# Reciprocals of the softmax spread by TensorE from a repeated column, in an eight-core scan and transformer kernel

**Profile.** How to read it: one execution, slowest core, us unless ns; L and a number is a source line. 1 busy time by engine, 2 the same in 40 slices (tenths; PEclk the granted TensorE clock), 3 DMA queues, 4 the chain that set the end, 5 groups by cost and what they waited for, 6 DMA issues and landing times. The chain is left out here.

```text
span 1325.8 us, 25460 instructions; the slowest of 8 cores (1318.3 to 1325.8 us)
## 1 busy us (share of the span) xinstructions
PE 1236.9 (93%) x8118; PEld 829.3 (63%) x8118; DVE 862.1 (65%) x2266; ACT 874.5 (66%) x2229; POOL 176.0 (13%) x223
## 2 busy tenths in 40 slices
PE   8888999999999889999999989899999999887997
PEld 4665556566568756656566767565565668664656
DVE  6687778666536778776655466777666545646744
ACT  4655778766754578777767446787767674546754
POOL 3343000002002310000110132000001102410002
PEclk9898999999999999999999999999999999989998
DMA  5004213012001112242110011122411100015100
GB/s 164 2 1 130 60 48 79 21 35 63 17 19 45 31 47 59 61 113 68 30 47 27 23 39 38 47 53 73 123 37 37 45 27 27 24 28 140 44 5 4
DMA packets 52687, 65.68 MB, mean 50 GB/s; under 512 B 9808, under 2 KB 33616, under 8 KB 52560
## 3 DMA queue, kind: packets, MB, share of 16 engines
q1 hardware_dynamic: 51024, 60.92, 17.5%
q0 software_dynamic: 1536, 3.15, 0.8%
HBM read 30.28 MB, written 5.70 MB: 27 GB/s over the span
## 5 line engine op out<-in xcount | busy, mean ns | idle before, releaser
L1902 DVE CUSTOM_DVE_ANT_0 ps_s<-ps_s,masks 128x1024 f32<-128x1024 f32 (+7 forms) x416 | 321.5, 783 | 154.6 <-PE ps_s L2425 152.3
L1410 ACT ACTIVATE arena<-ps_t 128x512 f32<-128x512 f32 (+3 forms) x624 | 291.0, 505 | 154.0 <-PE ps_t L2456 149.8
L1433 ACT ACTIVATE arena<-ps_s,negmax 128x1024 f32<-128x1024 f32 (+7 forms) x416 | 317.5, 763 | 65.1 <-DVE negmax L1902 61.1
L2456 PEld LDWEIGHTS ps_t<-ident,arena 128*128 128x128 f32 x1920 | 208.6, 141 | 199.6 <-issue 168.0
L2456 PE MATMUL ps_t<-ident,arena 128*128 128x128 f32 x1920 | 297.6, 284 | 8.8 <-ACT arena L1410 5.8
L2425 PE MATMUL ps_s<-keys,queries 64*128 64x512 f32 (+5 forms) x1248 | 292.5, 545 | 7.0 <-DVE arena L1939 3.6
L2481 PE MATMUL ps_o<-arena 128*64 128x256 f32 x1920 | 230.2, 384 | 1.8 <-issue 1.1
L2481 PEld LDWEIGHTS ps_o<-arena 128*64 128x64 f32 x1920 | 130.8, 136 | 71.6 <-issue 17.1
L2425 PEld LDWEIGHTS ps_s<-keys,queries 64*128 64x128 f32 x1248 | 95.2, 185 | 80.2 <-issue 70.3
L1926 DVE TENSOR_TENSOR arena<-ps_o,r_out 128x256 f32<-128x256 f32 x104 | 44.0, 423 | 105.7 <-PE ps_o L2481 85.2
L1433 ACT ACTIVATION_READ_ACCUMULATOR arena<-ps_s,negmax 128x1 f32 x416 | 88.4, 212 | 0.0
(11 more groups left out here) (301 smaller groups left out, 1704.1 us busy)
## 6 DMA issues: line engine op xcount, KB each, us to landing
arena<-arena SPq DMA_DIRECT2D x316, 64.0 KB, 2.0
arena<-w_experts SPq DMA_DIRECT2D x32, 384.0 KB, 5.5
queries<-queries SPq DMA_DIRECT2D x48, 128.0 KB, 2.4
wqkv<-w_attn SPq DMA_DIRECT2D x28, 192.0 KB, 2.5
wo<-w_o SPq DMA_DIRECT2D x28, 128.0 KB, 2.2
made<-arena SPq DMA_DIRECT2D x45, 64.0 KB, 1.6
gathered<-sent SPq DMA_DIRECT2D x9, 256.0 KB, 2.8
sent<-gathered SPq DMA_DIRECT2D x4, 256.0 KB, 7.1
```

The source lines that it names most:

```text
L1410: act.activation(prob_t[:, quad, p, hh, k0:k1, :], ps_t[:, ch % 2, 0:(k1 - k0) * P].rearrange("p (k n) -> p k n", n=P), ACT.Copy).then_inc ...
L1433: act.activation(prob[:, n % R_PROB, 0:w], scores_of(n, 0, w), ACT.Exp, scale=-1.0, bias=negmax[:, n % R_ROW:n % R_ROW + 1], accum_out=row ...
L1902: dve.tensor_tensor_reduce(out=scores_of(n, 0, w), in0=scores_of(n, 0, w), in1=mask, scale=1.0, scalar=3e38, op0=ALU.add, op1=ALU.min, acc ...
L2456: ins = pe.transpose(ps_t[:, ch % 2, k % CT * P:(k % CT + 1) * P], prob[:, n % R_PROB, k * P:(k + 1) * P], ident[:, :])
```

**Old kernel.**

| | us |
|---|---|
| median of three runs | 1337.79 |
| lowest and highest | 1329.38, 1397.28 |
| the profiled execution's own time | 1327.94 |
| its span (slowest core; the cores take 1318.3 to 1325.8) | 1325.8 |
| PE busy | 1236.9 (93%) |
| weight loads (PEld) busy | 829.3 (63%) |
| VectorE busy | 862.1 (65%) |
| ScalarE busy | 874.5 (66%) |

**Reference program.**

```python
scores = jnp.einsum('bhqd,bhkd->bhqk', q, k) / jnp.sqrt(HD) + causal_bias
attn = jax.nn.softmax(scores, axis=-1)
out = jnp.einsum('bhqk,bhkd->bhqd', attn, v)
```

**Modification.** For quads with at most 512 keys, the copy to `r_wide` is left out. TensorE takes each column of reciprocals itself, repeated 64 times by a stride of zero, as the weights of a matmul with the identity matrix; each of the four writes 64 partitions and 128 columns. The other quads keep the copy and the two transposes. `WIDENED` lists these other quads, so that the semaphore counts fit.

```diff
+WIDENED = [n // 4 for n in range(0, len(UNITS), 4) if UNITS[n][6] > CT]
...
                 dve.reciprocal(rrow[:, 0:4], rowsum[:, col:col + 4]).then_inc(s_r, 1)
 
-                dve.wait_ge(s_r, j + 1)
-                dve.tensor_copy(r_wide[:, :].rearrange("p (h d) -> p h d", d=HD),
-                                rrow[:, 0:4].unsqueeze(2).to_broadcast([P, 4, HD])).then_inc(s_w, 1)
+                if j in WIDENED:
+
+                    dve.wait_ge(s_r, j + 1)
+                    dve.tensor_copy(r_wide[:, :].rearrange("p (h d) -> p h d", d=HD),
+                                    rrow[:, 0:4].unsqueeze(2).to_broadcast([P, 4, HD])).then_inc(s_w, 1)
...
             def spread(j):
 
-                pe.wait_ge(s_w, j + 1)
+                if j in WIDENED:
+                    pe.wait_ge(s_w, WIDENED.index(j) + 1)
+                else:
+                    pe.wait_ge(s_r, j + 1)
                 if j >= 1:
                     pe.wait_ge(s_oe, j)
                 else:
                     pe.wait_ge(s_orot, len(PIECES))
                 for p in range(2):
-                    ins = pe.transpose(head_rows(j)[:, p, :], r_wide[:, p * P:(p + 1) * P],
-                                       ident[:, :])
+                    if j in WIDENED:
+                        ins = pe.transpose(head_rows(j)[:, p, :], r_wide[:, p * P:(p + 1) * P],
+                                           ident[:, :])
+                        continue
+                    for hh in range(2):
+                        ins = pe.matmul(head_rows(j)[hh * HD:(hh + 1) * HD, p, :],
+                                        rrow[:, 2 * p + hh:2 * p + hh + 1].to_broadcast([P, HD]), ident[:, :],
+                                        start=True, stop=True)
                 ins.then_inc(s_rt, 1)
```

**Outcome.** Slower: a run takes 1.4% more time than it did.

The changed kernel is slower by 1.4%: the ratio to the kernel before is 1.0136, with a 95% interval of 1.0091 to 1.0181. The median of ten runs went from 1336.75 to 1351.39 us. The ratio leaves out the executions in which the cores of a die had a much lower granted clock, and as in part of the others a pair of cores had a clock near 0.96 and spans 13 to 15 us longer, only cores with a clock of at least 0.972 are compared from here on. Their median span was 1323.8 us before (104 spans) and 1342.7 us after (82 spans), 18.9 us more.

The account below looks back on a forecast made before the run. TensorE was taken to bound the touched attention: 0.33 to 0.43 us more per spread over 52 quads, 17 to 22 us, less a few us, is 14 to 20 us net. Expected 1352 us, range 1335 to 1369.

Parts of the forecast that it names:

- What bounds the kernel there: First half of each layer's attention: TensorE bounds, busy 49.34 of 50.00 us; 15.3 us of VectorE copies are off the path.
- The two passes of a plain f32 matmul: Spread of reciprocals on TensorE: plain f32 matmuls take two passes, 0.22 us each; two overlapped pairs 0.44 against 0.21 us.
- The overlap of the halves: Spread on TensorE: matmuls on 64-column halves overlap in pairs, so four half-width matmuls take two times 0.22 us.
- the 35 us of the case without overlap: Spread on TensorE: if halves don't overlap, four matmuls take 0.89 us, a loss of 35 us, to about 1370 us.
- The price of the half-width form: Spread on TensorE: about 0.10 us per entering or leaving, 0.10 to 0.20 us for one or two changes.
- The sum: All 52 touched quads: 0.33 to 0.43 us more each, 17 to 22 us of work, 14 to 20 us net.
- a few us: Touched quads: taken off the 17 to 22 us for waits the longer spread fills and for the freed VectorE.
- The strongest way to the other side: Touched quads, not slower: 15 us of freed copies shorten short VectorE waits as much as the matmuls add, giving 1333 us.

**Why the prediction was right, and which terms were too small.**

The main cause is the work on TensorE. The change spreads the reciprocals of a quad (four heads, one tile of queries) by four half-width f32 matmuls instead of two full-width transposes, for 52 quads. Counted over the first three layers, the stretches with 48 of those quads (the touched stretches) grew from 300.6 to 317.0 us, and the stretches with 45 quads that the change leaves alone stayed at 508.5 us.

**What bounds the kernel there.** The prediction said TensorE, and that VectorE's freed time would hardly come back. With the 52 copies left out and TensorE's work unchanged, the touched stretches took 298.5 us: 2.1 us came back of 14.1 us of copies. Putting the copies back into the changed kernel cost 1.6 us. This held. But the window of 50 us from which the prediction took a TensorE busy for 49.34 us shows the fullest part; over the whole stretches PE was busy 289.77 of 302.00 us, which left more waits to fill than the prediction allowed for.

**The two passes of a plain f32 matmul.** The prediction counted 0.44 us for four half-width matmuls in two overlapped pairs, against 0.21 us for the transposes. Two full-width f32 matmuls in place of the transposes took 0.447 us. This held, but only 0.13 of the 0.23 us more showed in the stretch (6.3 us over 48 quads); the rest filled waits.

**The overlap of the halves.** The prediction took from the product with the values that two matmuls on different halves of the array cost one. With the lower halves left out the spread took 0.581 us, with all four 0.587 us. This held, and so the 35 us of the case without overlap didn't come.

**The price of the half-width form.** The prediction gave 0.10 to 0.20 us for entering and leaving. This term was mis-sized: it is 0.30 us, 0.145 us within and right behind the spread, 0.094 us more on the transpose ahead of it and 0.057 us more on the transpose behind it. Against full-width f32 matmuls it cost 12.2 us over 48 quads, 0.25 us each. The prediction had taken it from the length of one run of sixteen half-width records, which doesn't show what the instructions ahead of it and behind it lose.

**The sum.** Expected were 17 to 22 us more work on TensorE and, less "a few us", 14 to 20 us more time. By the starts, a quad with transposes on both sides holds TensorE (0.587 - 0.218) + 0.094 + 0.057 = 0.52 us longer; taken for all 52, which is an estimate, that is 27 us. The stretches grew by 16.4 us over 48 quads: the copies -2.1 us, the second pass +6.3 us, the half-width form +12.2 us. Without the copies that is 18.5 us, or 20 us over 52, so some 7 us of the 27 filled waits. Two terms were thus too small, the price of the form and the waits, and their errors nearly cancel: that the net came out within 14 to 20 us is in part luck. So is it that the forecast of 1352 us lies beside the median of 1351.39 us: the medians of ten runs differ by 14.6 us, while the ratio means 18.2 us (12 to 24).

**The strongest way to the other side**, that 15 us of freed copies would make up for the matmuls, would have needed copies on the path. They were worth about 2 us. Its 1333 us doesn't follow either: copies that give back as much as the matmuls take would leave the time at 1337.79 us.

What stays open is how much the last layer's four quads cost; the parts outside the three layers' attention vary by 8 to 15 us from core to core in one execution.

**What to carry to other kernels.**

Before work is moved from an engine with slack to one that is full, count what the full engine is held by it, start to start, with the instructions ahead of it and behind it included. A few short half-width matmuls between full-width ones pay for the change of form each time, here 0.30 us for matmuls worth 0.44 us; whether they would pay less next to other work of their own form was not tested. A transpose of an f32 tile did in one pass what a plain f32 matmul with the identity did in two (0.218 against 0.447 us for two of each), so the copy that allows the transpose can be the cheaper way.

**What the runs showed of the hardware.**

Entering the half-width form (128 rows by 64 columns) held TensorE 0.094 us longer on the transpose ahead and 0.05 us longer on its own first pass, and leaving it 0.095 us before the next instruction and 0.057 us more on that one where it is a transpose (an f32 matmul there took 0.213 instead of 0.112 us). The weight loads (PEld) show when it happens. First the loads of a spread before the change, then those of the transpose ahead, of the spread and of the work behind it after the change, all on core 5:

```profile
178.93 0.25 PEld L2468 LDWEIGHTS ps_o<-ident,r_wide 128*128 128x128 f32 x2
...
178.76 0.14 PEld L2459 LDWEIGHTS ps_t<-ident,arena 128*128 128x128 f32 x1 [0.76 <-issue]
179.02 0.41 PEld L2479 LDWEIGHTS ps_o<-ident,rrow 128*64 128x64 f32 x8
179.61 1.86 PEld L2368 LDWEIGHTS ps_o<-wo,arena 128*128 128x128 f32 x16 [0.17 <-issue]
```

Before, the first load starts 0.11 us ahead of the first matmul (178.93 and 179.04), so it overlaps the work ahead. At each change of form the load starts with its matmul (179.02 and 179.03, 179.61 and 179.61): nothing is loaded ahead across it. The Trainium skill, page "TensorEngine Tiling (Array Packing)", section "Key Properties", says that a change of tiling mode drains the engine, though not one of tile. The trace agrees: the four matmuls of a spread, on two tiles of one mode, pay once for entering and once for leaving, and a pass between costs 0.109 us as in a stream of full-width transposes.

I had not expected the halves to overlap when two matmuls of the upper half are issued ahead of two of the lower half. Their records start in pairs 13 ns apart (7 ns with the halves in turn), and with the lower halves left out they start singly, in nearly the same total time (0.581 against 0.594 us). The records don't name the half, but pairs of an upper and a lower half are what remains, and these pairs aren't in program order; this is argued by elimination and not seen directly. The Trainium skill, page "TensorE: Matmul & The Clock Gate", section "The mechanism", describes a reorder window through which a weight load for another group of rows, or for the background weight buffer, is pulled ahead of matmuls in flight, and says that matmuls themselves start and end in program order. For the starts of matmuls on two column halves, the pairs measured here speak against that order.
